# A sandwich block on one core: the first feed-forward tile's projection and layer norms made inside the last attention head

## The chip, the cores and the metric

One core of one Trainium2 chip runs the whole program. The metric is the device time of one execution in microseconds; of the kernel before, three runs are given, and their median is the number to compare with.

## The reference, cut to what matters

x is 4096 rows of 256 in float32. A causal attention of 16 heads of 16 columns is followed by a gated feed-forward net with 1024 hidden columns, both with a layer norm (no scale or shift) around them:

```python
x = x + layernorm(attn(layernorm(x)))        # attn ends with out @ w_o + b_o
x = x + layernorm(ffn(layernorm(x)))
# ffn(x): h = silu(x @ w1.T * s1) * (x @ w2.T * s2)
#         h = gelu(h @ h1.T * sh1); h = gelu(h @ h2.T * sh2); h @ w3.T * s3
# layernorm(x): (x - mean) / sqrt(var + 1e-5)
```

## The kernel before, in words

The program has three stages, each a block at whose end all engines meet. The first makes queries, keys and values and leaves them in DRAM and in `v_all`. The second, `attend` (from line 471), runs the 16 heads, written out one after the other. The third, `feed_forward` (from line 914), works on 8 tiles of 512 rows in the order 4, 5, 6, 7, 0, 1, 2, 3 (`ffn_tile`, line 878).

**A head** is 36 quads (`NQ`) of four score tiles of 128 keys by 512 queries. For each quad TensorE makes the scores (line 807) and takes the row maxima off (line 816), ScalarE makes exponentials (line 645), GpSimd masks those on the diagonal (line 612), and one quad later TensorE sums the values (`values`, line 761, products in line 776) in one PSUM bank. The four columns of a quad walk through different query tiles: from quad 20 on, the tile that the feed-forward stage takes first (tile 4) has all its keys. Its rows are copied out by ScalarE (`copy_out`, line 624) and stored by SP (line 465 the rows, line 467 the weight sums). Between the scores, TensorE and VectorE make the next head's row maxima ("side units", lines 742 to 758); in the last head these end early, and three PSUM banks (4 to 6) are free from then on. Each head's queries and keys lie in one of two pairs of stacks; the last head uses pair 1, so pair 0 is free in it.

**The end of the last head.** SP's queue holds, in order: the last weight's load (`h2`, line 567), the stores of the head before, the loads of the row maxima (line 529), and behind `heads_written_out` the store of tile 4's rows of head 15, a wait for that store, and `load_attention` (line 890): two DMAs for the 256 attention rows (line 894) and 16 broadcasts for the heads' weight sums (line 897). VectorE checks the weights' low bits (`check_weights`, line 687), then waits for those loads, takes the reciprocal of the sums (line 700) and multiplies (line 701, `normalise_first`). TensorE, behind the scores of quad 35, turns the result of the check (line 834) and projects tile 4's rows by `w_o` (line 909, 16 products into banks 4 and 5); then come the values of quads 34 and 35. ScalarE's last copy (line 628) ends the stage. VectorE has meanwhile written `exact` (`set_exact`, line 704).

**The start of the feed-forward stage.** TensorE reads `exact` into a register (line 1180) and releases VectorE. VectorE does `front` for the first tile (line 1092): bias add (line 1096), statistics (lines 1065, 1069, 1071), square root on ScalarE (line 1010), reciprocal (line 1074), normalise (line 1076), add x (line 1103), and statistics, root and normalise once more. TensorE transposes the rows (`turn`, line 1194), ScalarE copies the high half (`copy_xh`, line 1019), VectorE subtracts it for the low half (`front_low`, line 1113). Then a branch on `exact` (line 1291) chooses between the tiles written out with fast products and a loop with exact ones. The products of a tile are in line 1207 (gate stage and two hidden layers) and line 1269 (`w3`). For every later tile, the front is made inside the tile before, with waits of VectorE on loads that SP issues early in that tile (line 977); the reciprocal of its weight sums is line 1089, behind the gate stage.

Of the kernel before, what the change touches and what calls it, by code (L numbers as in the profile page):

```python
# [26 lines left out]
P = 128  # L27
S = 4096
# [326 lines left out]
COPIES = CB + 1  # L355
LATER = CB * CB * NT
# [113 lines left out]

def attend(nc, io, qk_d, v_all, attn_d, den_d, raw_d, weights, consts, front, exact, ident, causal, stacks,
           values_sb, stored, qk_stored, v_done, ps):
# [5 lines left out]
    with ExitStack() as ctx:  # L478
# [11 lines left out]
        bits_one = sb("bits_one", [1, 1])  # L490

        raw_moved = sem("raw_moved")
        w_loaded = {n: sem("loaded_" + n) for n in weights}
        ffn_loaded, front_loaded, front_done = sem("ffn_loaded"), sem("front_loaded"), sem("front_done")
        stack_loaded, doubled = [sem(f"stack_loaded{n}") for n in range(2)], sem("doubled")
# [23 lines left out]
        with nc.Block() as block:  # L519

            @block.sync
            def _(sp):
# [34 lines left out]
                def head(h, u):  # L557
# [37 lines left out]
                load_attention(sp, attn_d, den_d, front, ffn_tile(0), front_loaded)  # L595
# [27 lines left out]
            def _(act):  # L623
# [24 lines left out]
                heads_written_out(head)  # L648
                copy_out(H - 1, 1, slice(0, P), NQ)

            @block.vector
            def _(dve):
# [84 lines left out]
                normalise_first(chain)  # L737
                set_exact(chain)

            @block.tensor  # L740
            def _(pe):
# [39 lines left out]
                def head(h, u):  # L781
# [75 lines left out]
                heads_written_out(head)  # L857
                values(H - 1, 1, NQ - 1)
# [31 lines left out]
def load_attention(sp, attn_d, den_d, front, j, loaded):  # L890

    cols = bass.ds(j * TOK, TOK)
    for k in range(KD):
        sp.dma_start(front["attn"][:, k], attn_d[k * P:(k + 1) * P, cols]).then_inc(loaded, 16)
    for h in range(H):
# [18 lines left out]
def feed_forward(nc, io, attn_d, den_d, weights, consts, front, exact, ident, stacks, values_sb, attn_stored, ps):  # L914
# [3 lines left out]
    with ExitStack() as ctx:  # L918
# [17 lines left out]
        a_h, a_l, b_h, b_l = (s_[:].rearrange("p (k n) -> p k n", k=FB) for pair in stacks for s_ in pair)  # L936
# [7 lines left out]
        first_link, link, end_link = sem("first_link"), sem("link"), sem("end_link")  # L944
# [7 lines left out]
        out_done, stored, passed = sem("out_done"), sem("stored"), sem("passed")  # L952
        BF, NF = 0, 4
# [19 lines left out]
        with nc.Block() as block:  # L973

            @block.sync
            def _(sp):
# [19 lines left out]
                sp.dma_start(xin[:], x_v[ffn_tile(0)]).then_inc(x_loaded, 16)  # L996
# [6 lines left out]
                sp.wait_ge(stored, 16 * NT + 16)  # L1003

            @block.scalar
            def _(act):
# [48 lines left out]
                sqrt_front(0, 0)  # L1055
                sqrt_front(0, 1)
# [330 lines left out]
```

## Time and profile before

| | us |
|---|---|
| median of 3 runs (2423.51 to 2425.12) | 2424.07 |
| the profiled execution, its own time | 2423.58 |
| its span in the trace | 2421.6 |
| TensorE busy in the span | 2370.3 (98%) |
| VectorE busy | 1902.8 (79%) |
| ScalarE busy | 1417.9 (59%) |
| GpSimd busy | 159.1 (7%) |

All times in the rows are microseconds from the span's start. PE is TensorE, PEld its weight loads, DVE VectorE, ACT ScalarE, POOL GpSimd, SP the engine whose queue issues the DMAs; a q behind a name means the engine's sequencer. Ends of matmuls are modelled, so a busy TensorE need not be at its peak. The granted clock is a share of full speed: 1.00 is 2.4 GHz, 0.50 is 1.2 GHz.

### The profile page before, as it was taken

How to read it: one execution, taken by the hardware profiler on the slowest of the kernel's cores; microseconds unless marked ns; L12 is line 12 of the kernel's file. 1: busy time of each engine (PE TensorE's matmuls, PEld its weight loads, DVE VectorE, ACT ScalarE, POOL GpSimd, SP SyncE). 2: the span in 40 equal slices, each digit the busy share in tenths (PEclk: the TensorE clock that was granted, in tenths of full speed). 3: DMA queues.
4: the chain of work that ended last, by engine and by line, in shares of the span. 5: the costliest groups of instructions: out<-in, count | busy, mean ns of one | idle time of the engine just before them, and what ended most of it. 6: DMA issues, size and time to landing. Idle time of an engine off the chain costs nothing. (4 is left out here: it accounts for less than half of the span.)

```text
span 2421.6 us, 41960 instructions
## 1 busy us (share of the span) xinstructions
PE 2370.3 (98%) x15170; PEld 1377.2 (57%) x15170; DVE 1902.8 (79%) x4321; ACT 1417.9 (59%) x2776; POOL 159.1 (7%) x538
## 2 busy tenths in 40 slices
PE   8899999999999999999999999999799999999998
PEld 5544444444444444444444444444488888888887
DVE  6699898898898988988989889886556557556653
ACT  2207777777777777777777777778523333333341
POOL 1000100101101001001010010010100000000000
PEclk9859999999999999999999999999899999999999
DMA  5767314124043141240330422402110011001000
GB/s 187 233 209 196 56 21 76 27 50 76 4 73 56 22 76 32 45 76 9 68 65 12 76 37 40 76 19 76 40 27 10 26 36 36 9 27 35 10 1 18
DMA packets 52461, 137.19 MB, mean 57 GB/s; under 512 B 13296, under 2 KB 28144, under 8 KB 43632
## 3 DMA queue, kind: packets, MB, share of 16 engines
q1 hardware_dynamic: 52256, 134.52, 24.3%
q8 instruction: 121, 1.98, 0.4%
q14 instruction: 84, 0.69, 0.1%
HBM read 72.86 MB, written 36.96 MB: 45 GB/s over the span
## 5 line engine op out<-in xcount | busy, mean ns | idle before, releaser
L669 DVE TENSOR_REDUCE a_part_max<-ps 128x1 f32<-128x512 f32 (+3 forms) x2176 | 1273.2, 636 | 143.9 <-PE ps L751 136.8
L645 ACT ACTIVATE a_probs<-ps 128x512 f32<-128x512 f32 (+3 forms) x2304 | 1113.0, 568 | 450.6 <-PE ps L816 447.9
L751 PE MATMUL ps<-k_stack,q_stack 64*128 64x512 f32 (+3 forms) x2304 | 882.5, 438 | 10.1 <-DMA qk_parts<-p_hi 7.3
L816 PE MATMUL ps<-a_row_max,a_ones 33*128 33x512 f32 (+3 forms) x2304 | 758.3, 401 | 0.0
L807 PE MATMUL ps<-q_stack,k_stack 64*128 64x512 f32 (+3 forms) x2304 | 744.0, 406 | 3.5 <-DMA a_row_max<-a_neg_rows 3.5
L807 PEld LDWEIGHTS ps<-q_stack,k_stack 64*128 64x128 f32 x2304 | 372.4, 186 | 481.6 <-ACT a_probs L645 442.8
L776 PE MATMUL ps<-a_probs,v_all 128*32 128x512 f32 (+2 forms) x4608 | 592.8, 569 | 0.2
L751 PEld LDWEIGHTS ps<-k_stack,q_stack 64*128 64x128 f32 x2304 | 421.1, 190 | 214.0 <-DVE a_part_max L669 150.1
L816 PEld LDWEIGHTS ps<-a_row_max,a_ones 33*128 33x128 f32 x2304 | 408.8, 185 | 20.2 <-issue 6.2
L1207 PE MATMUL ps<-q_stack,ffn_h 128*128 128x512 f32 x1024 | 400.7, 391 | 0.0
L1207 PE MATMUL ps<-k_stack,ffn_h 128*128 128x512 f32 x1024 | 398.7, 389 | 0.0
L612 POOL TENSOR_SCALAR_AFFINE_SELECT a_probs<-a_probs 128x128 f32<-128x128 f32 x512 | 147.3, 293 | 1455.4 <-ACT a_probs L645 1451.4
L1207 PEld LDWEIGHTS ps<-q_stack,ffn_h 128*128 128x128 f32 x1024 | 192.3, 188 | 40.0
L1207 PEld LDWEIGHTS ps<-k_stack,ffn_h 128*128 128x128 f32 x1024 | 192.2, 188 | 39.9
L1027 ACT ACTIVATE f_ring<-ps,ffn_h_s 128x512 f32<-128x512 f32 x128 | 85.0, 687 | 216.0 <-PE ps L1207 206.9
L1117 DVE CAST q_stack<-f_ring 128x512 fp32r<-128x512 f32 x128 | 54.3, 424 | 161.3 <-ACT f_ring L1027 161.3
L776 PEld LDWEIGHTS ps<-a_probs,v_all 128*32 128x32 f32 x4608 | 90.9, 108 | 138.7 <-ACT a_probs L645 90.2
L674 DVE CUSTOM_DVE_ANT_0 ps<-ps,causal 128x128 f32<-128x128 f32 x512 | 142.7, 300 | 0.0
L1148 DVE SCALAR_TENSOR_TENSOR f_ring<-ps,ffn_w_s,f_ring 128x512 f32<-128x512 f32 x64 | 47.5, 750 | 90.4 <-ACT f_ring L1047 53.1
L1207 PE MATMUL ps<-f_xh,ffn_w 128*128 128x512 f32 x256 | 102.2, 399 | 2.1 <-DVE f_xl L1113 2.1
L1207 PE MATMUL ps<-f_xl,ffn_w 128*128 128x512 f32 x256 | 101.9, 398 | 0.0
L1118 DVE TENSOR_TENSOR k_stack<-f_ring,q_stack 128x512 fp32r<-128x512 f32 x128 | 88.6, 692 | 4.4
(84 smaller groups left out, 1246.1 us busy)
## 6 DMA issues: line engine op xcount, KB each, us to landing
k_stack<-qk_parts SPq DMA_DIRECT2D x120, 128.0 KB, 4.8
q_stack<-qk_parts SPq DMA_DIRECT2D x120, 128.0 KB, 6.1
q_stack<-q_stack SPq DMA_DIRECT2D x30, 512.0 KB, 4.2
k_stack<-k_stack SPq DMA_DIRECT2D x30, 512.0 KB, 6.6
qk_parts<-p_hi SPq DMA_DIRECT2D x8, 1024.0 KB, 4.5
qk_parts<-p_lo SPq DMA_DIRECT2D x8, 1024.0 KB, 7.5
ffn_h<-raw_h SPq DMA_DIRECT2D x2, 4096.0 KB, 14.3
p_xin<-in_x SPq DMA_DIRECT2D x8, 512.0 KB, 8.7
```

The source lines that it names most:

```text
L612: nc.gpsimd.affine_select(out=cols, in_=cols, compare_op=ALU.is_ge, fill=0.0, base=0, pattern=[[1, P]], channel_multiplier=-1).then_inc(ma ...
L645: nc.scalar.activation(probs[:, n % N_PROBS, c0:TOK], ps[:, PSUM_SCORES + n % N_SCORES, c0:TOK], ACT.Exp, scale=SCALE).then_inc(probs_made, 1)
L669: last = nc.vector.tensor_reduce(part_max[:, sb_, t0 // TOK:t0 // TOK + 1], ps[:, bank, col:col + w - on], AX.X, ALU.max)
L674: last = nc.vector.tensor_tensor_reduce(out=block_, in0=block_, in1=causal[:], scale=1.0, scalar=LOWEST, op0=ALU.add, op1=ALU.max, accum_o ...
L751: mm = nc.tensor.matmul(ps[:, bank, col:col + w], q_st[rows, sb_ * P:(sb_ + 1) * P], k_st[rows, t0:t0 + w], start=True, stop=True)
L776: mm = nc.tensor.matmul(ps[c * Q4:(c + 1) * Q4, PSUM_OUT, c0:TOK], v_all[:, h * HV + kb * VW:h * HV + kb * VW + Q4], probs[:, (g * CB + i) ...
L807: nc.tensor.matmul(ps[:, PSUM_SCORES + n % N_SCORES, c0:TOK], k_st[rows, kb * P:(kb + 1) * P], q_st[rows, j * TOK + c0:(j + 1) * TOK], sta ...
L816: nc.tensor.matmul(ps[:, PSUM_SCORES + n % N_SCORES, c0:TOK], ones[low], row_max[low, half * 2 + j % 2, c0:TOK], start=False, stop=True).t ...
L1027: nc.scalar.activation(ring[:, (FB + n) % N_RING], ps[:, BF + m % NF], ACT.Gelu, scale=scales[:, m:m + 1]).then_inc(gelu_done, 1)
L1117: chain.link(nc.vector.tensor_copy(dst_h, src))
L1118: nc.vector.tensor_tensor(dst_l, src, dst_h.bitcast(F32), ALU.subtract).then_inc(split_done, 1)
L1207: mm = nc.tensor.matmul(ps[:, bank], as_(w[:, k, m * P:(m + 1) * P]), as_(part[:, k]), start=(k == 0 and part is hi), stop=(k == w[:].shap ...
```

## The change

For the first feed-forward tile, the output projection is made behind the scores of quad 26 of the last head, and VectorE goes through both layer norms while the head's last quads run. Rows and sums of heads 0 to 14 are loaded early in the last head, those of head 15 behind its store; reciprocal and product are made in two halves of the columns. The inverse root is made by VectorE itself: a seed by a shift and a subtraction on the bits, and three Newton steps of four operations. TensorE transposes ahead of its last value product, ScalarE and VectorE make the two halves in the head's end. The rows lie in the space of the free stacks (y, x and x2 in `q_stack0`, the halves in `k_stack0`), so the feed-forward stage uses the stacks in the other order, and GpSimd copies x2 to its place at the start of that stage. `load_attention` is given the heads to load, and issues one DMA for the rows of each half of the columns that they touch, and one for each head's sums.

```diff
 LATER_QUADS = CB * NT
...
+PROJECT_AT = 26
+NEWTON_STEPS = 3
...
+def opening_views(stacks, rows):
+    k_st = stacks[0][1]
+    turned = lambda n: k_st[:, n * KD * TOK:(n + 1) * KD * TOK].rearrange("p (k n) -> p k n", k=KD)
+    return {"xh": turned(0), "xl": turned(1)} | {name: t[:] for name, t in rows.items()}
...
@@ attend, sync @@
                         hold(sp, values_made, h * NQ, passed)
                         load_weight("h2")
+                        sp.dma_start(opening["xin"], x_tiles(io["x"])[ffn_tile(0)]).then_inc(x0_loaded, 16)
...
                     load_rows(1, side_index(h, own))
...
+                    if h == H - 1:
+                        sp.wait_ge(stored[0], 16 * STORES * H)
+                        load_attention(sp, attn_d, den_d, front, ffn_tile(0), front_loaded, range(H - 1))
...
                 store(H - 1, 0, [CB - 1], 1)
                 sp.wait_ge(stored[0], 16 * (STORES * H + 2))
-                load_attention(sp, attn_d, den_d, front, ffn_tile(0), front_loaded)
+                load_attention(sp, attn_d, den_d, front, ffn_tile(0), rest_loaded, [H - 1])
                 store(H - 1, 0, range(CB - 1), CB)
...
@@ attend, scalar @@
                 heads_written_out(head)
+                act.wait_ge(turned0, 1)
+                for k in range(KD):
+                    nc.scalar.activation(opening["xh"][:, k], ps[:, PSUM_PROJ + k], ACT.Copy).then_inc(high0_done, 1)
                 copy_out(H - 1, 1, slice(0, P), NQ)
...
@@ attend, vector @@
-                def normalise_first(chain):
-                    dve.wait_ge(front_loaded, 16 * ATTENTION_LOADS)
-                    chain.link(nc.vector.reciprocal(front["den"][:], front["den"][:]))
-                    nc.vector.tensor_tensor(front["attn"][:], front["attn"][:], front["den"][:], ALU.mult
+                def normalise_first(chain, k):
+                    chain.link(nc.vector.reciprocal(front["den"][:, k], front["den"][:, k]))
+                    nc.vector.tensor_tensor(front["attn"][:, k], front["attn"][:, k], front["den"][:, k], ALU.mult
                                             ).then_inc(front_done, 1)
+
+                def inverse_root(chain):
+                    halved = nc.vector.tensor_scalar(seed0[:], var0[:].bitcast(I32), 1, None, ALU.logical_shift_right)
+                    chain.link(halved)
+                    chain.link(nc.vector.tensor_scalar(rstd0[:].bitcast(I32), seed0[:], -1.0, float(0x5f3759df),
+                                                       ALU.mult, ALU.add))
+                    for _ in range(NEWTON_STEPS):
+                        chain.link(nc.vector.tensor_tensor(step0[:], rstd0[:], rstd0[:], ALU.mult))
+                        chain.link(nc.vector.tensor_tensor(step0[:], step0[:], var0[:], ALU.mult))
+                        chain.link(nc.vector.tensor_scalar(step0[:], step0[:], -0.5, 1.5, ALU.mult, ALU.add))
+                        chain.link(nc.vector.tensor_tensor(rstd0[:], rstd0[:], step0[:], ALU.mult))
+
+                def layer_norm(chain, dst, src):
+                    for c in range(CB):
+                        last = nc.vector.bn_stats(stats0[:, c], src[:, c])
+                    chain.link(last)
+                    for c in range(CB):
+                        last = nc.vector.bn_aggr(mv0[:, c], stats0[:, c])
+                    chain.link(last)
+                    chain.link(nc.vector.tensor_scalar(var0[:], mv0[:, :, 1], EPS, None, ALU.add))
+                    inverse_root(chain)
+                    for c in range(CB):
+                        last = nc.vector.tensor_scalar(dst[:, c], src[:, c], mv0[:, c, 0:1], rstd0[:, c:c + 1],
+                                                       ALU.subtract, ALU.mult)
+                    return last
+
+                def open_first(chain):
+                    y, xin, x2 = opening["y"], opening["xin"], opening["x2"]
+                    bo = consts["b_o"][:].unsqueeze(1).to_broadcast([P, 2, D])
+                    for b in range(N_PROJ):
+                        dve.wait_ge(proj0_made, b + 1)
+                        last = nc.vector.tensor_tensor(y[:, 2 * b:2 * b + 2],
+                                                       ps[:, PSUM_PROJ + b].rearrange("p (c d) -> p c d", c=2), bo,
+                                                       ALU.add)
+                        last.then_inc(proj0_read, 1)
+                    dve.wait_ge(proj0_read, N_PROJ)
+                    chain.link(layer_norm(chain, y, y))
+                    dve.wait_ge(x0_loaded, 16)
+                    chain.link(nc.vector.tensor_tensor(x2, xin, y, ALU.add))
+                    layer_norm(chain, y, x2).then_inc(normed0, 1)
+
+                def low_first():
+                    for k in range(KD):
+                        dve.wait_ge(high0_done, k + 1)
+                        nc.vector.tensor_tensor(opening["xl"][:, k], ps[:, PSUM_PROJ + k],
+                                                opening["xh"][:, k].bitcast(F32), ALU.subtract)
...
                 check_weights(chain)
-                normalise_first(chain)
+                dve.wait_ge(front_loaded, 16 * (ATTENTION_LOADS - 1))
+                normalise_first(chain, 0)
+                dve.wait_ge(rest_loaded, 2 * 16)
+                normalise_first(chain, 1)
+                open_first(chain)
                 set_exact(chain)
+                low_first()
...
@@ attend, tensor @@
+                        if is_last(h) and g == PROJECT_AT:
+                            pe.wait_ge(side_used, side_index(h, NU))
+                            pe.wait_ge(ffn_loaded, 16 * len(consts))
+                            pe.wait_ge(front_done, 2)
+                            for b in range(N_PROJ):
+                                project_out(nc, ps[:, PSUM_PROJ + b], b, front["attn"], consts["w_o"]
+                                            ).then_inc(proj0_made, 1)
                         if is_last(h) and g == NQ - 1:
-                            pe.wait_ge(side_used, side_index(h, NU))
                             pe.wait_ge(bits_made, 1)
...
-                            pe.wait_ge(ffn_loaded, 16 * len(consts))
-                            pe.wait_ge(front_done, 1)
-                            for b in range(N_PROJ):
-                                project_out(nc, ps[:, PSUM_PROJ + b], b, front["attn"], consts["w_o"])
...
                 heads_written_out(head)
+                pe.wait_ge(normed0, 1)
+                for k in range(KD):
+                    for c in range(CB):
+                        last = nc.tensor.transpose(ps[:, PSUM_PROJ + k, c * P:(c + 1) * P],
+                                                   opening["y"][:, c, k * P:(k + 1) * P], ident[:])
+                last.then_inc(turned0, 1)
                 values(H - 1, 1, NQ - 1)
...
@@ feed_forward @@
-        a_h, a_l, b_h, b_l = (s_[:].rearrange("p (k n) -> p k n", k=FB) for pair in stacks for s_ in pair)
+        b_h, b_l, a_h, a_l = (s_[:].rearrange("p (k n) -> p k n", k=FB) for pair in stacks for s_ in pair)
...
-                sp.dma_start(xin[:], x_v[ffn_tile(0)]).then_inc(x_loaded, 16)
+                sp.sem_inc(x_loaded, 16)
...
+            @block.gpsimd
+            def _(pool):
+                nc.gpsimd.tensor_copy(x2[:, 0], opening["x2"]).then_inc(x2_moved, 1)
...
-                sqrt_front(0, 0)
-                sqrt_front(0, 1)
-                copy_xh(0)
+                act.sem_inc(std_ready, 2)
+                act.sem_inc(xh_done, KD)
...
+                    if is_first(t):
+                        dve.wait_ge(x2_moved, 1)
                     for layer, (dst_h, dst_l) in enumerate(((b_h, b_l), (a_h, a_l))):
...
-                first = Chain(dve, first_link, 0)
-                front(0, 0, first)
-                front_low(0)
...
+                for passed_by, count in ((proj_used, NO), (x_read, 1), (var_ready, 2), (normed, 1), (xl_done, KD)):
+                    dve.sem_inc(passed_by, count)
...
-                            product(BF + n % NF, w, m, xh, xl)
+                            product(BF + n % NF, w, m, opening["xh"] if is_first(t) else xh,
+                                    opening["xl"] if is_first(t) else xl)
...
                 pe.sem_inc(proj_made, NO)
-                turn(0)
+                pe.sem_inc(xT_made, 1)
...
```

## Rows read from the trace of the kernel before

**Rows 1.** The page, busy tenths in 40 slices of the span: TensorE.
```profile
PE   8899999999999999999999999999799999999998
```

**Rows 2.** The chain of waits that ended last: start us, us, engine, tile, line.
```profile
1734.35 45.94 PE ps L1207 x192
...
1798.31 0.87 PE ps L1194 x8
...
1821.39 43.94 PE ps L1207 x192
```

**Rows 3.** Timeline around the stages' border: start us, us, engine, line, operation [idle before].
```profile
1712.94 0.38 PE L834 MATMUL ps<-ident,a_any_bits 128*1 128x128 f32 x2
...
1713.25 3.72 PE L909 MATMUL ps<-ffn_w_o,front_attn 128*128 128x256 f32 x16
1713.32 1.02 POOL L612 TENSOR_SCALAR_AFFINE_SELECT a_probs<-a_probs 128x128 f32<-128x128 f32 x4 [0.43 <-ACT a_probs L645]
...
1716.90 0.86 PE L776 MATMUL ps<-a_probs,v_all 128*32 128x256 f32 x16
1717.82 0.60 ACT L628 ACTIVATE values<-ps 128x512 f32<-128x512 f32 x1 [4.16 <-PE ps L776]
...
1719.61 1.29 DVE L1096 TENSOR_TENSOR f_y<-ps,ffn_b_o 128x512 f32<-128x512 f32 x2 [5.80 <-PEq L1180]
...
1728.85 1.38 DVE L1076 TENSOR_SCALAR f_y<-f_x,f_mv,f_rstd 128x256 f32<-128x256 f32 x4
...
1730.28 1.97 PE L1194 MATMUL ps<-ident,f_y 128*128 128x128 f32 x8 [12.53 <-DVE f_y L1076]
1732.29 1.09 ACT L1019 ACTIVATE f_xh<-ps 128x512 fp32r<-128x512 f32 x2 [3.69 <-PE ps L1194]
1732.92 1.29 DVE L1113 TENSOR_TENSOR f_xl<-ps,f_xh 128x512 fp32r<-128x512 f32 x2 [2.69 <-ACT f_xh L1019]
```

**Rows 4.** Stretches: length, busy PE, PEld, DVE, ACT, POOL; granted clock, DMA share, GB/s.
```profile
104.40:106.60 2.20, 0.00 (x0) 0.00 (x0) 0.73 (x2) 0.00 (x0) 0.00 (x0) 1.00 0.23 51
106.70:111.60 4.90, 0.00 (x0) 0.00 (x0) 0.30 (x1) 1.28 (x1) 2.40 (x4) 0.50 0.72 252
...
1717.80:1721.10 3.30, 0.00 (x0) 0.00 (x0) 1.45 (x3) 1.88 (x2) 0.00 (x0) 1.00 0.26 71
1721.20:1730.20 9.00, 0.00 (x0) 0.00 (x0) 7.96 (x29) 0.41 (x2) 0.00 (x0) 0.50 0.42 134
1734.40:1738.20 3.80, 3.80 (x9) 3.03 (x10) 0.00 (x0) 0.96 (x2) 0.00 (x0) 0.50 0.19 39
```

**Rows 5.** Timeline of TensorE in the last head: the values behind quad 26's scores.
```profile
1693.69 1.06 PE L776 MATMUL ps<-a_probs,v_all 128*32 128x512 f32 x8
```

**Rows 6.** Timelines of SP's queue and of VectorE: loading and dividing the attention rows.
```profile
1683.36 0.84 SPq L894 DMA_DIRECT2D front_attn<-attn_rows  x2
1684.24 8.23 SPq L897 DMA_DIRECT2D front_den<-weight_sums  x16
...
1693.92 6.55 DVE L700 RECIPROCAL front_den<-front_den 128x1024 f32<-128x1024 f32 x1 [16.09 <-DMA front_den<-weight_sums]
1700.51 1.23 DVE L701 TENSOR_TENSOR front_attn<-front_attn,front_den 128x1024 f32<-128x1024 f32 x1
```

**Rows 7.** Timeline of VectorE: two small operations, the second waiting for the first.
```profile
1649.71 0.17 DVE L657 CAST a_neg_pair<-a_neg_max 128x16 fp32r<-128x16 f32 x1
1649.92 0.17 DVE L658 TENSOR_TENSOR a_neg_pair<-a_neg_max,a_neg_pair 128x16 fp32r<-128x16 f32 x1
```

**Rows 8.** Timeline of GpSimd: the mask beside line 701's product.
```profile
1701.00 0.89 POOL L612 TENSOR_SCALAR_AFFINE_SELECT a_probs<-a_probs 128x128 f32<-128x128 f32 x1 [2.31 <-ACT a_probs L645]
```

**Rows 9.** Line 1291 on TensorE's sequencer, at either end of the tiles: ns min/median/max, starts.
```profile
L1291 PEldq COMPARE_BRANCH  x1: 78/78/78, 1730.3 to 1730.3; - x1
...
L1291 PEldq COMPARE_BRANCH  x1: 3841/3841/3841, 2409.9 to 2409.9; - x1
```

**Rows 10.** Timeline of VectorE: the first tile's reciprocal for the second tile's rows.
```profile
1753.39 6.55 DVE L1089 RECIPROCAL front_den<-front_den 128x1024 f32<-128x1024 f32 x1
```

More of the change, by code:

```diff
@@ L468, in store_values @@
                      values_sb[c * Q4 + DK:c * Q4 + DK + 1, half]).then_inc(stored[half], 16)
+def opening_views(stacks, rows):
+    k_st = stacks[0][1]
+    turned = lambda n: k_st[:, n * KD * TOK:(n + 1) * KD * TOK].rearrange("p (k n) -> p k n", k=KD)
+    return {"xh": turned(0), "xl": turned(1)} | {name: t[:] for name, t in rows.items()}
 def attend(nc, io, qk_d, v_all, attn_d, den_d, raw_d, weights, consts, front, exact, ident, causal, stacks,
-           values_sb, stored, qk_stored, v_done, ps):
+           values_sb, stored, qk_stored, v_done, opening, ps):
     with ExitStack() as ctx:
@@ L490, in attend @@
         bits_one = sb("bits_one", [1, 1])
+        stats0, mv0, var0 = sb("stats0", [P, CB, 6]), sb("mv0", [P, CB, 2]), sb("var0", [P, CB])
+        seed0, rstd0, step0 = sb("seed0", [P, CB], I32), sb("rstd0", [P, CB]), sb("step0", [P, CB])
         raw_moved = sem("raw_moved")
@@ L494, in attend @@
         ffn_loaded, front_loaded, front_done = sem("ffn_loaded"), sem("front_loaded"), sem("front_done")
+        rest_loaded, x0_loaded, proj0_made, proj0_read = (sem("rest_loaded"), sem("x0_loaded"), sem("proj0_made"),
+                                                          sem("proj0_read"))
+        normed0, turned0, high0_done = sem("normed0"), sem("turned0"), sem("high0_done")
         stack_loaded, doubled = [sem(f"stack_loaded{n}") for n in range(2)], sem("doubled")
@@ L887, with load_attention @@
 ATTENTION_LOADS = KD + H
-def load_attention(sp, attn_d, den_d, front, j, loaded):
+def load_attention(sp, attn_d, den_d, front, j, loaded, of=range(H)):
     cols = bass.ds(j * TOK, TOK)
     for k in range(KD):
-        sp.dma_start(front["attn"][:, k], attn_d[k * P:(k + 1) * P, cols]).then_inc(loaded, 16)
-    for h in range(H):
+        rows = [h * DK - k * P for h in of if h * DK // P == k]
+        if rows:
+            sp.dma_start(front["attn"][rows[0]:rows[-1] + DK, k],
+                         attn_d[k * P + rows[0]:k * P + rows[-1] + DK, cols]).then_inc(loaded, 16)
+    for h in of:
         at = h * DK % P
@@ L911, in project_out, with feed_forward @@
     return mm
-def feed_forward(nc, io, attn_d, den_d, weights, consts, front, exact, ident, stacks, values_sb, attn_stored, ps):
+def feed_forward(nc, io, attn_d, den_d, weights, consts, front, exact, ident, stacks, values_sb, attn_stored, opening,
+                 ps):
     with ExitStack() as ctx:
@@ L943, in feed_forward @@
         x_loaded, loaded = sem("x_loaded"), sem("loaded")
-        first_link, link, end_link = sem("first_link"), sem("link"), sem("end_link")
+        link, end_link = sem("link"), sem("end_link")
         attn_done, x_read, normed = sem("attn_done"), sem("x_read"), sem("normed")
@@ L952, in feed_forward @@
         out_done, stored, passed = sem("out_done"), sem("stored"), sem("passed")
+        x2_moved = sem("x2_moved")
         BF, NF = 0, 4
@@ L1168, in tile @@
                     assert not is_first(t) or chain.n == base + L_FRONT + L_FFN, chain.n - base
-                first = Chain(dve, first_link, 0)
-                front(0, 0, first)
-                front_low(0)
-                assert first.n + 1 == L_FRONT, first.n
+                for passed_by, count in ((proj_used, NO), (x_read, 1), (var_ready, 2), (normed, 1), (xl_done, KD)):
+                    dve.sem_inc(passed_by, count)
                 tiles(dve, tile)
@@ L1317, in build @@
         exact = ctx.enter_context(nc.sbuf_tensor("exact", [1, 1], I32))
-        stacks = [tuple(ctx.enter_context(nc.sbuf_tensor(f"{w}_stack{u}", [P, S], F32R)) for w in "qk")
-                  for u in range(2)]
+        with nc.sbuf_tensor("q_stack0", [P, S], F32R) as q_stack0:
+            pass
+        rows = {n: ctx.enter_context(nc.sbuf_tensor("opening_" + n, [P, CB, D], F32)) for n in ("y", "xin", "x2")}
+        ctx.enter_context(nc.sbuf_tensor("opening_rest", [P, CB, D], F32))
+        k_stack0, q_stack1, k_stack1 = (ctx.enter_context(nc.sbuf_tensor(n, [P, S], F32R))
+                                        for n in ("k_stack0", "q_stack1", "k_stack1"))
+        stacks = [(q_stack0, k_stack0), (q_stack1, k_stack1)]
+        opening = opening_views(stacks, rows)
         sem = lambda name: ctx.enter_context(nc.semaphore(name))
@@ L1339, in build @@
         attend(nc, io, qk_d, v_all, attn_d, den_d, raw_d, weights, consts, front, exact, ident, causal, stacks,
-               values_sb, stored, qk_stored, v_done, ps)
-        feed_forward(nc, io, attn_d, den_d, weights, consts, front, exact, ident, stacks, values_sb, stored, ps)
+               values_sb, stored, qk_stored, v_done, opening, ps)
+        feed_forward(nc, io, attn_d, den_d, weights, consts, front, exact, ident, stacks, values_sb, stored, opening, ps)
 def kernel(**inputs):
```

## The prediction, made before the changed kernel ran

> **What bounds the kernel now.** I read the page's slices first: TensorE is busy to nine tenths everywhere, except in one slice after seven tenths of the span that shows 7 [rows 1]. The chain of waits tells that apart: from there to the end it is TensorE alone, and the first tile's first three layers take 45.94 us where every later tile's take 43.94 [rows 2]. The timeline of that place shows the hole. TensorE ends attention's last value product at 1716.90 + 0.86 = 1717.76 and begins the first feed-forward product at 1734.35 [rows 2, 3]; in the 16.59 us between, it makes eight transposes and nothing else, while VectorE goes through the layer norms of one tile [rows 3]. The stretches give the clock: full until 1721.1, half from 1721.2, after 3.4 us without work, half still over the first 3.8 us of products [rows 4]. So up to 16.6 us of hole and 2.0 us of slow products could be won here, 0.77% of the time. Everywhere else TensorE sets the pace and the change touches nothing.
>
> **Part 1, the output projection moves forward, from the last quad to quad 26.** Its 16 products take from 1713.25 to 1716.90, 3.65 us of TensorE [rows 3], before as after: what follows quad 26 moves back by 3.65, and what followed the projection stays. Sum: 0. The new place is at 1693.69, where the values of quad 25 begin [rows 5]; the operands must be there. Now they are ready at 1700.51 + 1.23 = 1701.74 [rows 6], 8.05 us too late, so the change splits them. Heads 0 to 14 are loaded with 17 DMAs early in the last head, where SP has nothing else due; the sixteen broadcasts now cost 8.23 us, 0.51 each [rows 6]. Only two DMAs are left behind the last head's store. They go out from 1683.36; two at 0.51 end by 1684.4, and the reciprocal began 1.5 us after the last broadcast's issue ended (1693.92 against 1692.47), so VectorE starts at 1685.9. The reciprocal and the product of half the columns cost half of 6.55 + 1.23 = 3.9 us [rows 6], so the rows are ready at 1689.8, 3.9 us ahead of TensorE. Even if the first half were also done only from 1685 on, it would end at 1692.8, before 1693.69. Cost 0, hidden under quads 22 to 26; past 3.9 us every microsecond of delay is one of TensorE, and the queue behind that wait holds all scores and values.
>
> **Part 2, the layer norms move under the last nine quads.** TensorE ends the second bank at 1693.69 + 3.65 = 1697.34; VectorE ends its second bias add 0.03 + 0.69 later, at 1698.05 (two adds take 1.29 [rows 3]). Before, from the end of the second add (1720.90) to the last normalised row (1728.85 + 1.38 = 1730.23) passed 9.33 us [rows 3]. The square roots on ScalarE go; I do not credit them. Added are two Newton chains of 2 + 3 x 4 = 14 dependent operations on 128x4. No such chain is in the trace. The nearest rows are two dependent operations on 128x16: 0.17 each, started 0.21 apart [rows 7]. The bounds are 0.17 and half of a 128x1024 add's cost, 0.61; I take 0.21, as the row is of the same kind. That is 28 x 0.21 = 5.9 us, and the normalised rows stand at 1698.05 + 9.33 + 5.9 = 1713.3. TensorE comes for them at 1712.94 + 3.65 = 1716.59 (end of quad 35's scores), plus 0.31 for the bits' product, plus 0.45 for the values of quad 34 (half of 0.86), so at 1717.35 [rows 3]. Slack 4.0 us: cost 0 up to 0.35 us an operation; at 0.61 the chains take 17.1 us and TensorE waits 7.2.
> The two-input add over 128x1024 now runs beside GpSimd's masks. The one row of such a meeting shows a mask of 0.89 us, held until VectorE's 1.23 us product ended [rows 6, 8]; a mask held up to 1.2 us is needed a whole quad later, so 0, bound 1.2. The x load goes behind the last weight's load, early in the last head, and is used only behind the first layer norm: 0. GpSimd's copy of x2 has no row; a mask of 128 columns takes some 0.26 [rows 3], eight times that is 2.1 us, and it is first waited for behind the whole gate stage: 0.
>
> **Part 3, what stays on the path between the last scores and the first product.** In times of before:
> - transposes from 1717.35 at the full clock, 0.87 as in later tiles [rows 2] and not 1.97 [rows 3]: 1718.22. The last values after them need masks ending at 1714.34 + 3.65 = 1717.99 [rows 3]: covered, barely.
> - first high half on ScalarE 0.60, then two subtractions on VectorE, 1732.92 - 1732.29 = 0.63 and 1.29 [rows 3]: with one hand-off of 0.03, 1720.17. The copy of the values (0.60) runs on ScalarE beside it, behind 1.09 of halves: 1719.95, not last.
> - the end of the stage: the last copy of before ended at 1717.82 + 0.60 = 1718.42, and VectorE's add, freed by TensorE's read of the flag, began at 1719.61: 1.19 us [rows 3]. After: 1721.36.
> - the branch on the flag, 0.08 [rows 9], and the hand-off from VectorE's last subtraction to the first product, 0.14 (1734.35 - 1734.21 [rows 2, 3]): 1721.58.
> The first product starts at 1721.6 instead of 1734.35: **12.8 us** less.
> The clock: TensorE's idle time is now 1718.6 to 1721.6, 3.0 us. Two rows bound what follows: it was still full 3.3 us after the work ended at 1717.76, and elsewhere, after work that ended by 104.4, it was half from 106.7 on [rows 4]. So 3.0 us may or may not let it fall: gain 0 to 2.0. I take 0, as one idle stretch of only 2.3 us was enough.
> **Sum:** the profiled execution had 2423.58 (span 2421.6); less 12.8 is 2410.8. The median, 2424.07, is 0.49 above it; from it the change gives **2411.3**.
> Later tiles: SP loads tile 1's rows from the start of the stage: 8 stores and 19 DMAs at 0.51 and two waits of 1.5 from 1720.4 end at 1737.2; VectorE asks for them 19.0 us after the first product (1753.39 - 1734.35 [rows 10]), at 1740.6. Slack 3.4: 0.
>
> **A rule against it.** The branch on the flag took 0.08 us at 1730.30, but the next product started only at 1734.35, so up to 4.0 us of code loading may lie hidden behind what the transposes' results go through; the same line's branch at the end of the tiles took 3.84 [rows 9]. The sum goes by 0.08, the row of this branch itself; the other end is 3.8 more.
> The Trainium skill (Runtime: NRT & Kernel Launch, Instruction fetch mechanics) says that code is fetched ahead in sequence, and that a taken branch to code outside what is fetched must wait for it. By that rule, if the fast path is reached by a taken branch, the outcome is the second rival below; the 3.84 us at the other end agree with it.
>
> **The rivals.**
> 1. *Clock holds.* The shorter idle stretch doesn't let the clock fall: 2.0 us more, 2409.3. For it: the 3.3 us at the full clock after 1717.76 [rows 4]. Against: the 2.3 us.
> 2. *Code loading surfaces* behind the branch, or a wait of that size stands before the last values: 3.84 - 0.08 = 3.8 us back, 2415.1. For: the 3.84 us. Against: 0.08 at this branch.
> 3. *Half eaten at quad 26.* If splitting the loads shortens nothing, the rows come 8.05 us late and the clock falls under the wait (2.0): 2421.4, within 0.2%. Against: 3.9 us of slack.
> 4. *Slower.* The same wait, at quad 26 on the two late loads: it decides when they land over 3.9 + 12.8 - 2.0 = 14.7 us later than worked out, since TensorE then idles for as long as the hole did, at a low clock after. At 20 us late: 2411.3 + 16.1 + 2.0 = 2429.4. For it: everything of the last nine quads stands behind that one wait, and the place is 19.6 us earlier than now. Against: only two DMAs stand behind the store.
>
> **How the numbers follow.** Forecast 0.60, clock holds 0.19, code loading 0.12, half eaten 0.05, slower 0.04. A measurement of this kernel can tell about 0.2% (4.8 us) from no change. The first three are faster by more: 0.91; the fourth is the same, 0.05; the last 0.04. The range runs from the clock's case, less 0.8 for terms of 0.1 to 0.3 that may be counted twice, to the upper end of code loading: 2408.5 to 2415.5.
>
> **What would show it.** The output projection at quad 26 with no idle time ahead of it, and the transposes likewise; 3.0 us between the last value product and the first feed-forward product; the first tile's three layers at 45.9 if the clock fell and 43.9 if not. The forecast is wrong if TensorE waits for VectorE at quad 26 or at the transposes, if small operations start over 0.35 us apart, or if the idle stretch at the stage's border is over 5 us.

## The result, and the profile after

The changed kernel takes 2411.44 us (median of 6 runs, 2409.90 to 2412.76) against 2424.99 (6 runs, 2423.51 to 2426.85) for the kernel before: a ratio of 0.9944, 95% interval 0.9933 to 0.9955, some 13.6 us. The profiled executions stand at 2409.90 and 2423.58, with spans of 2408.2 and 2421.6, so 13.68 us apart.

On the page, TensorE's dip to 7 is gone:

```profile
PE   8899999999999999999999999999999999999998
```

The chain of waits of the changed kernel answers to [rows 2]. The first tile's first three layers start at 1721.48 and still take longer than a later tile's 43.94:

```profile
1721.48 45.43 PE ps L1300 x192
...
1807.99 43.94 PE ps L1300 x192
```

TensorE's timeline answers to [rows 3, 5]: the values of quad 20, the projection between two quads' values, then the bits' product, the transposes, the last values and the first feed-forward product.

```profile
1680.98 1.07 PE L852 MATMUL ps<-a_probs,v_all 128*32 128x512 f32 x8
...
1692.91 3.72 PE L996 MATMUL ps<-ffn_w_o,front_attn 128*128 128x256 f32 x16
1696.56 1.06 PE L852 MATMUL ps<-a_probs,v_all 128*32 128x512 f32 x8
...
1715.80 0.27 PE L916 MATMUL ps<-ident,a_any_bits 128*1 128x128 f32 x1
...
1716.55 1.09 PE L939 MATMUL ps<-ident,opening_y 128*128 128x128 f32 x8
1717.57 0.43 PE L852 MATMUL ps<-a_probs,v_all 128*32 128x128 f32 x8
1721.48 5.04 PE L1300 MATMUL ps<-k_stack,ffn_w 128*128 128x512 f32 x14 [3.49 <-issue]
```

Neither the projection nor the transposes have an idle time in brackets: TensorE waited for neither. The one bracket left is 3.49 at the border.

VectorE's timeline shows by how much the operands were early. The divided rows stand at 1689.85 + 0.69 = 1690.54 (TensorE: 1692.91), the normalised rows at 1709.99 + 1.38 = 1711.37 (TensorE: 1716.55). Ahead of it, SP's queue issues the last load that they wait for.

```profile
1682.93 0.42 SPq L984 DMA_DIRECT2D front_den<-weight_sums  x1
```

```profile
1686.46 3.35 DVE L721 RECIPROCAL front_den<-front_den 128x512 f32<-128x512 f32 x1 [5.43 <-DMA front_den<-weight_sums]
1689.85 0.69 DVE L722 TENSOR_TENSOR front_attn<-front_attn,front_den 128x512 f32<-128x512 f32 x1
...
1696.67 0.69 DVE L758 TENSOR_TENSOR opening_y<-ps,ffn_b_o 128x512 f32<-128x512 f32 x1 [1.03 <-PE ps L996]
...
1699.45 0.17 DVE L727 TENSOR_SCALAR a_seed<-a_var 128x4 int32<-128x4 int32 x1
...
1703.82 1.23 DVE L765 TENSOR_TENSOR opening_x<-opening_xin,opening_y 128x1024 f32<-128x1024 f32 x1
...
1709.99 1.38 DVE L748 TENSOR_SCALAR opening_y<-opening_x,a_mv,a_rstd 128x256 f32<-128x256 f32 x4
...
1718.38 1.29 DVE L772 TENSOR_TENSOR k_stack<-ps,k_stack 128x512 fp32r<-128x512 f32 x2 [1.70 <-ACT k_stack L670]
```

The stretches answer to [rows 4], with the same columns. The clock is still full over the 3.4 us without work and over the first 1.4 us of products; it is half, which is 1.2 GHz, from 1723.0, and full again from 1726.4.

```profile
1718.00:1721.40 3.40, 0.00 (x0) 0.00 (x0) 1.29 (x2) 2.53 (x4) 1.04 (x1) 1.00 0.06 15
1721.50:1722.90 1.40, 1.40 (x6) 1.18 (x7) 0.00 (x0) 0.22 (x1) 0.00 (x0) 1.00 0.26 63
1723.00:1726.30 3.30, 3.30 (x9) 2.55 (x8) 0.75 (x1) 0.95 (x2) 0.00 (x0) 0.50 0.15 16
1726.40:1730.00 3.60, 3.60 (x17) 2.96 (x16) 2.42 (x4) 1.97 (x5) 0.00 (x0) 1.00 0.98 338
```

To compare profiles I use two lengths. The *stretch* runs from the start of quad 20's values, ahead of all of TensorE's work that the change moves, to the first feed-forward product: 1734.35 - 1681.80 = 52.55 us before and 1721.48 - 1680.98 = 40.50 after. The *layers* are the chain's first row of 192 products. The 13.68 us are then 0.82 before quad 20 (not shown to be the change's: over the profiles of this study these values start anywhere from 1679.6 to 1683.1), 12.05 in the stretch, 0.51 in the layers and 0.28 outside the span (1.98 to 1.70), up to rounding.

### The profile page after: what moved, and what is told of

It reads as the page before. It is cut to its first block and busy times, and to the rows that moved or that the text cites. A ratio compares the mean times of both kernels' runs of the same rounds, so it can differ in the third digit from the quotient of the medians.

```text
span 2408.2 us, 41994 instructions
## 1 busy us (share of the span) xinstructions
PE 2368.2 (98%) x15170; PEld 1375.5 (57%) x15170; DVE 1908.0 (79%) x4349; ACT 1416.3 (59%) x2773; POOL 160.8 (7%) x539
## 3 DMA queue, kind: packets, MB, share of 16 engines
q8 instruction: 121, 1.98, 0.3%
## 5 line engine op out<-in xcount | busy, mean ns | idle before, releaser
L1300 PE MATMUL ps<-f_xh,ffn_w 128*128 128x512 f32 x224 | 88.4, 395 | 0.0
L1300 PE MATMUL ps<-f_xl,ffn_w 128*128 128x512 f32 x224 | 88.4, 394 | 0.0
## 6 DMA issues: line engine op xcount, KB each, us to landing
ffn_h<-raw_h SPq DMA_DIRECT2D x2, 4096.0 KB, 15.2
```

The costliest lines, as they stand in the source:

```text
L1300: mm = nc.tensor.matmul(ps[:, bank], as_(w[:, k, m * P:(m + 1) * P]), as_(part[:, k]), start=(k == 0 and part is hi), stop=(k == w[:].shap ...
```

## The experiments

Theory: the whole gain is the time that TensorE no longer idles at the border, and it depends on two slacks, the loads ahead of quad 26 and the layer norms ahead of the transposes. Rivals: the split of the loads does nothing, the place does nothing, the Newton steps cost or save something themselves, the clock is what counts. All runs beside each other:

| kernel | median us (range) | stretch | layers |
|---|---|---|---|
| before | 2424.99 (2423.51–2426.85) | 52.55 | 45.94 |
| changed | 2411.44 (2409.90–2412.76) | 40.50 | 45.43 |
| e1_unsplit | 2422.16 (2420.68–2423.52) | 51.24 | 43.77 |
| e2_project35 | 2425.98 (2425.00–2427.36) | 55.10 | 45.78 |
| e3_newton6 | 2412.45 (2411.75–2413.26) | 40.47 | 46.31 |
| e4_newton9 | 2417.57 (2417.35–2420.31) | 46.51 | 46.43 |
| e5_project24 | 2411.10 (2410.86–2413.17) | 41.00 | 45.41 |
| e6_root_act | 2418.72 (2417.44–2421.66) | 47.99 | 45.41 |
| e7_turn_late | 2413.91 (2410.75–2416.47) | 42.02 | 46.11 |
| e8_fill | 2412.26 (2410.80–2412.59) | 42.58 | 43.58 |
| e9_fill3 | 2409.32 (2408.34–2410.49) | 40.50 | 43.78 |
| e10_fill_pairs | 2409.78 (2408.94–2411.31) | 40.05 | 43.76 |
| e11_again (changed, unaltered) | 2412.67 (2410.61–2413.33) | 40.50 | 46.35 |

Stretch and layers are read from one profiled execution of each kernel. The kernel before, run beside them, had medians of 2424.98 (e1 to e4), 2424.36 (e5 to e8) and 2424.90 (e9 to e11). The changed kernel itself, run on two occasions, has medians 1.2 apart; a smaller difference between kernels of different occasions says nothing.

**Loads not split (e1_unsplit).**

```diff
-    if h == H - 1: load_attention(..., front_loaded, range(H - 1))
-    load_attention(..., rest_loaded, [H - 1])
+    load_attention(..., front_loaded)
-    normalise_first(chain, 0); dve.wait_ge(rest_loaded, 2 * 16); normalise_first(chain, 1)
+    normalise_first(chain)        # 128x1024, behind all 18 loads
-    pe.wait_ge(front_done, 2)
+    pe.wait_ge(front_done, 1)
```

> Edit: the attention rows of all 16 heads are loaded behind the last head's store, as before the change, and divided in one piece; the projection stays at quad 26. My theory (the split of the loads is what lets the projection move): the divided rows are ready at about 1701 instead of 1690.5, TensorE comes to the projection at 1692.9 and waits 8.1 us; the clock falls under that wait, which costs up to 2.0 more: 2411.4 + 8 to 10 = 2419.5 to 2421.5. Rival (TensorE's queue has slack behind quad 26, or the exponentials catch up): less than 4 us more, under 2415.5.

Timelines of VectorE and TensorE in this kernel:

```profile
1695.17 6.55 DVE L719 RECIPROCAL front_den<-front_den 128x1024 f32<-128x1024 f32 x1 [16.00 <-DMA front_den<-weight_sums]
1701.76 1.22 DVE L720 TENSOR_TENSOR front_attn<-front_attn,front_den 128x1024 f32<-128x1024 f32 x1
```

```profile
1703.13 6.39 PE L991 MATMUL ps<-ffn_w_o,front_attn 128*128 128x256 f32 x16 [8.01 <-DVE front_attn L720]
...
1734.37 0.93 PE L1295 MATMUL ps<-k_stack,ffn_w 128*128 128x512 f32 x3 [3.48 <-DVEq L1261]
```

Its stretches around the wait:

```profile
1695.20:1698.30 3.10, 0.00 (x0) 0.00 (x0) 3.10 (x1) 0.92 (x3) 0.29 (x1) 1.00 0.00 0
1698.40:1703.10 4.70, 0.00 (x0) 0.00 (x1) 4.55 (x2) 0.00 (x0) 0.00 (x0) 0.50 0.00 0
1703.20:1708.50 5.30, 5.30 (x13) 4.22 (x14) 0.69 (x1) 0.00 (x0) 0.00 (x0) 0.50 0.00 0
```

The wait is 8.01 and the clock falls under it, so the projection takes 6.39 instead of 3.72: 8.0 + 2.7 = 10.7, and the stretch grew by 10.74. The split, of the loads and of the division together, is worth most of the change: without it the median is 2422.16, 0.7 above the expected end. The edit undoes both at once, and the rows show the parts: counted from quad 20's values (1683.13 here), the last reciprocal starts after 12.04 us instead of 5.48, and from there to the product's end pass 7.81 us instead of 4.08. So the early loads bring 6.6 us and the two halves 3.7, of which some 2.3 are left over as slack. This is the third rival's case; it had 2421.4.

**The projection where it was, at quad 35 (e2_project35).**

```diff
-PROJECT_AT = 26
+PROJECT_AT = 35
```

> Edit: the projection of the first feed-forward tile moves back from quad 26 to quad 35; layer norms with Newton steps, transposes and halves stay in the head. My theory (the gain is the layer norms' 14 us under quads 27 to 35, and nothing else): they are exposed again between the projection and the transposes; the normalised rows stand at about 1730.6, the first feed-forward product comes at about 1736.4 instead of 1721.5, and the clock is low as before the change: 2411.4 + 15.4 = 2426.8, a little slower than the kernel before. Rival (the gain comes from leaving out the square roots' round trips and the hand-offs at the start of the stage): it stays under 2418.

VectorE and TensorE:

```profile
1730.59 1.38 DVE L748 TENSOR_SCALAR opening_y<-opening_x,a_mv,a_rstd 128x256 f32<-128x256 f32 x4
```

```profile
1732.03 1.97 PE L939 MATMUL ps<-ident,opening_y 128*128 128x128 f32 x8 [13.84 <-DVE opening_y L748]
```

With all the rest of the change in place, TensorE again waits for the layer norms, 13.84 us where before it was 12.53 [rows 3], and the transposes run at half clock again. The gain is the place, not the Newton steps: the median is back at 2425.98 (2426.8 expected). The stretch is 14.6 us longer than the changed kernel's. That and the 10.7 us of e1_unsplit are not to be added: without the place the split gains nothing, and without the split the place gains 2.8 us (2424.98 to 2422.16).

**Longer chains (e3_newton6, e4_newton9).**

```diff
-NEWTON_STEPS = 3
+NEWTON_STEPS = 6      # e4_newton9: 9
```

> Edit: six Newton steps instead of three, 24 dependent operations on 128x4 more. My theory: at 0.20 us each they take 4.8 us, and the normalised rows, which now stand 5.2 us before TensorE comes for them, still stand in time: no change, 2411.4 within 1. Rival (VectorE's small two-input operations hold GpSimd's masks, and so TensorE): 1 to 5 us more.

> Edit: nine Newton steps instead of three, 48 dependent operations on 128x4 more. My theory: 9.6 us at 0.20 each, 4.4 us beyond the slack of 5.2: TensorE waits 4.4 us ahead of the transposes, the clock falls earlier and the transposes run partly at half speed: 2411.4 + 4.4 to 6 = 2415.8 to 2417.4. Rival (VectorE is hidden altogether, some other wait ends last at the border): no change.

VectorE's last normalised rows with six steps, and TensorE's transposes with nine:

```profile
1716.82 1.38 DVE L748 TENSOR_SCALAR opening_y<-opening_x,a_mv,a_rstd 128x256 f32<-128x256 f32 x4
```

```profile
1722.30 1.97 PE L939 MATMUL ps<-ident,opening_y 128*128 128x128 f32 x8 [5.06 <-DVE opening_y L748]
```

Six steps end at 1718.20, and the transposes start at 1718.26 with no wait: the slack is just used up, and the time moves by 1.0, within what can be told. Nine steps wait 5.06 us where 4.4 were expected, and the median rises by 6.1, 0.2 above the expected end. The slack of some 5 us is real, and past it VectorE's time is TensorE's.

**Two quads earlier (e5_project24).**

```diff
-PROJECT_AT = 26
+PROJECT_AT = 24
```

> Edit: the projection moves from quad 26 to quad 24, 5.1 us earlier. My theory: the divided rows stand at 1690.5, TensorE comes at 1687.9 and waits 2.7 us with all scores behind it, and gets nothing back for it, as the layer norms were hidden anyway: 2411.4 + 2.7 = 2414.1, up to 2.0 more if the clock falls under the wait. Rival (ScalarE and VectorE make up for it): no change.

SP's queue, VectorE and TensorE:

```profile
1683.47 0.42 SPq L984 DMA_DIRECT2D front_den<-weight_sums  x1
```

```profile
1685.28 3.35 DVE L721 RECIPROCAL front_den<-front_den 128x512 f32<-128x512 f32 x1 [3.74 <-DMA front_den<-weight_sums]
```

```profile
1689.51 3.69 PE L996 MATMUL ps<-ffn_w_o,front_attn 128*128 128x256 f32 x16 [1.05 <-DVE front_attn L722]
```

A miss: the wait is 1.05, not 2.7, the stretch grew by only 0.50, and the median did not rise. The last load landed 1.8 us after its issue at 1683.47, where in the changed kernel's profile it took 3.5 (1682.93 to 1686.46); with that landing the wait would have been some 2.8 (an estimate: 1.05 + 3.53 - 1.81). About half of the wait was made up in the next quads; by what was not shown (ScalarE may catch up during such a wait).

So the slack at quad 26 is not one number. In the eleven profiles with the split, VectorE's reciprocal starts 1.8 to 2.0 us after that load's issue in five (e3, e4, e5, e6, e9) and 3.0 to 3.6 us in the six others, the changed kernel's among them. With the projection at quad 26, the rows are then 3.9 to 4.1 us ahead of TensorE in the first case and 2.3 to 2.6 in the second.

**The roots on ScalarE (e6_root_act).**

```diff
-    inverse_root(chain)
+    dve.wait_ge(std0_ready, n); reciprocal(rstd0, step0)
+ROOTS_AT = (29, 32)   # ScalarE, ahead of these quads in the last head:
+    act.wait_ge(var0_ready, n); activation(step0, var0, ACT.Sqrt).then_inc(std0_ready, 1)
```

> Edit: no Newton steps; the two square roots go to ScalarE, between its exponentials ahead of quads 29 and 32 of the last head, with a reciprocal on VectorE. My theory: each costs ScalarE two table loads of 1.28 us and 0.2 for the root, 2.8 us, of which its idle time of 0.4 to 0.6 us a quad takes a part; TensorE waits for score banks: 2.0 to 2.5 us each, 2415.4 to 2416.4. Rival (ScalarE has room in the last head, Newton steps were not needed): no change, or 0.5 less.

ScalarE and TensorE:

```profile
1702.63 1.28 ACT L661 ACT_TABLE_LOAD   x1
...
1704.76 1.28 ACT L669 ACT_TABLE_LOAD   x1
...
1713.94 1.28 ACT L661 ACT_TABLE_LOAD   x1
...
1716.26 1.28 ACT L669 ACT_TABLE_LOAD   x1 [0.82 <-PE ps L901]
```

```profile
1704.80 1.07 PE L861 MATMUL ps<-a_probs,v_all 128*32 128x512 f32 x8 [1.40 <-ACT values L649]
...
1706.60 0.58 PE L892 MATMUL ps<-q_stack,k_stack 64*128 64x256 f32 x1 [0.74 <-ACT a_probs L669]
```

One stretch of it:

```profile
1706.70:1716.80 10.10, 10.10 (x40) 4.70 (x40) 3.57 (x15) 7.06 (x14) 1.05 (x3) 0.50 0.00 0
```

The direction was right and the size was not: 2418.72, 2.3 above the expected end, the stretch 7.5 us longer. Four table loads of 1.28 are 5.1; what was not counted is that TensorE's stops of 1.40 and 0.74 us were followed by ten microseconds at half clock. The Newton steps pay at this place, where ScalarE's exponentials would have to change tables for a root: they are worth some 7 us against this version, which still stands 5.6 below the kernel before. Other places for the roots were not tried.

**The transposes and halves back in the feed-forward stage (e7_turn_late).**

```diff
-    transposes, high and low halves in the last head (opening["xh"], opening["xl"])
+    turn(0, opening["y"]); copy_xh(0); front_low(0)     # in feed_forward
```

> Edit: the transposes and the two halves go back to the start of the feed-forward stage, behind the flag; projection and layer norms stay in the head. My theory: the stage before ends about 2 us sooner, and the transposes, halves and their hand-offs stand on the path again behind the border: the first product comes 0.5 to 2.6 us later (less if the clock stays full), 2412 to 2414. Rival (the meeting of the engines at the border hides nothing, each hand-off adds): 4 us or more.

TensorE:

```profile
1718.27 1.26 PE L1279 MATMUL ps<-ident,opening_y 128*128 128x128 f32 x8 [1.87 <-DVEq L1257]
```

The stretch grew by 1.52 and the median by 2.5, to 2413.91, inside the expected 2412 to 2414; its five runs scatter over 5.7 us, and the profiled one is the fastest. By this profile the transposes and halves made early carry 1.5 of the 12.05 us; the rest goes with the hidden layer norms (e2_project35).

**Keeping TensorE at work over the border (e8_fill, e9_fill3).** Both add products that nobody reads, behind the last values and again ahead of the read of the flag.

```diff
+FILL = 6                       # e9_fill3: 3
     values(H - 1, 1, NQ - 1)
+    for n in range(FILL): nc.tensor.matmul(ps[:, PSUM_SCORES, 0:D], ident[:], consts["w_o"][:, 0], ...)
...
+    for n in range(FILL): nc.tensor.matmul(ps[:, BF, 0:D], ident[:], wo[:, 0], ...)
     flag = pe.value_load(exact ...
```

> Edit: twelve products whose results nobody reads, six behind the last values and six at the start of the feed-forward stage ahead of the flag's read, each 128x128 by 128x256. My theory (the 1.5 us that the first tile's first three layers take over later tiles' 43.9 is the clock): the idle stretch is cut, the clock stays full, and those layers take 43.9: 2411.4 - 1.5 = 2409.9. Rival (TensorE reads the flag only when its products are through, or the fall comes all the same): 0 to 1.5 us more.

> Edit: as the run with twelve products that nobody reads, but three behind the last values and three ahead of the flag's read, as each took 0.47 us and the twelve ran past the meeting of the engines and past the flag. My theory (the clock is worth 1.5 us): the first product comes as in the changed kernel, the clock stays full and the first tile's three layers take 43.9: 2411.4 - 1.5 = 2409.9. Rival (the products delay the border by as much as the clock gives): no change.

With six fills, TensorE's timeline and then the chain of waits:

```profile
1719.91 2.86 PE L945 MATMUL ps<-ffn_w_o,ident 128*128 128x256 f32 x12
1723.07 2.83 PE L1277 MATMUL ps<-ffn_w_o,ident 128*128 128x256 f32 x12 [0.30 <-PEq L535]
```

```profile
1725.90 43.58 PE ps L1305 x192
```

With three fills, the same two views:

```profile
1717.88 1.56 PE L945 MATMUL ps<-ffn_w_o,ident 128*128 128x256 f32 x6
1719.93 1.53 PE L1277 MATMUL ps<-ffn_w_o,ident 128*128 128x256 f32 x6 [0.49 <-PEq L535]
```

```profile
1721.47 43.78 PE ps L1305 x192
```

The chain of the changed kernel, run once more beside them (e11_again):

```profile
1723.33 46.35 PE ps L1300 x192
```

Six fills take 2.86 and 2.83 us, 0.47 each, twice what I had counted; each product shows as two records (x12 for six). They ran past the point where the engines meet and moved the first product back by 2.1 us. The layers fell to 43.58, so the clock's part held, but it was all given back: the median, 2412.26, is a miss, 0.9 above even the rival's upper end. With three, the first product stays where it was (stretch 40.50) and the layers take 43.78. The median is 2409.32 against 2412.67 for the unaltered kernel beside it, and the ranges don't overlap; the layers account for 46.35 - 43.78 = 2.57 of the 3.35. The ratio to the kernel before is 0.9937 (0.9923 to 0.9951). With the next run, this is the fastest version found.

**Halves by pairs (e10_fill_pairs).**

```diff
-    last.then_inc(turned0, 1)            # once, behind all eight transposes
+    last.then_inc(turned0, 1)            # behind each four; two fills there, three ahead of the flag
-    act.wait_ge(turned0, 1)
+    act.wait_ge(turned0, k + 1)
```

> Edit: two products that nobody reads behind the last values and three ahead of the flag's read, and each half of the columns goes to ScalarE and VectorE as soon as its own four transposes are through. My theory: the border's last work is VectorE's second subtraction, which comes 0.4 to 0.6 us sooner; with the full clock 2411.4 - 2.0 = 2409.4. Rival (ScalarE's copy of the values ends last instead): no more than the run with three and three.

The stretch is 0.45 shorter, 40.05, as the theory had it; the median, 2409.78, can't be told from e9_fill3's.

> The changed kernel once more, on the chip of the two runs beside it. Both theories: 2411.4 within 1; the stretch from quad 20's values to the first feed-forward product as in its first profile, 40.5 us, while the time from the start to quad 20 may differ by 1 to 3 us from execution to execution.

The repeat has the same stretch, 40.50, with layers of 46.35 instead of 45.43: in these two profiles the border's length is steady and the clock's price is not. Its median, 2412.67, is 1.2 above the first, a little outside the 1 that was expected.

## Why the prediction was right, and where its terms were off

**Part 1, the projection at quad 26, cost 0: right, with less slack in this profile.** The projection takes 3.65 us from its start to the next values' start (1692.91 to 1696.56), as before, and TensorE did not wait. Its "16 products" are sixteen records of eight products, two for each, as the fills show; the step goes by their time, so its sum stands. The rows were ready 2.4 us ahead of TensorE, not 3.9: VectorE started 3.1 us after the end of the last load's issue (1683.35 to 1686.46), where the step took 1.5 from [rows 6]. In e3, e4, e6 and e9 the slack was the 3.9 to 4.1 that the step had. e1_unsplit bears out the 8.05 us by which the unsplit rows come late (8.01).

**Part 2, the layer norms, cost 0: right.** Most Newton operations took 0.16 to 0.17 (a few up to 0.24) and started some 0.20 apart (forecast 0.21, between bounds of 0.17 and 0.61), and the slack was 5.2 us, not 4.0: from the second add's end to the last normalised row passed 14.0 us (1697.36 to 1711.37) where the step had 9.33 + 5.9 = 15.2, with the roots' round trips to ScalarE still in its 9.33. The squeeze of e3 and e4 places the edge where those numbers put it. The mask beside VectorE's add was held up, within the bound. GpSimd's timeline has that mask and the copy of x2:

```profile
1703.86 1.33 POOL L631 TENSOR_SCALAR_AFFINE_SELECT a_probs<-a_probs 128x128 f32<-128x128 f32 x1 [2.31 <-ACT a_probs L664]
...
1719.95 1.04 POOL L1097 COPY f_x<-opening_x 128x1024 f32<-128x1024 f32 x1 [2.75 <-POOLq L534]
```

The mask, some 0.26 elsewhere [rows 3], took 1.33 from 1703.86 and ended within 0.14 of the add (1703.82 + 1.23 = 1705.05): the price was 1.1, near the bound of 1.2, and nothing waited for it. The Trainium skill (SBUF — State Buffer, SBUF: two separate sides) says that a VectorE operation with two SBUF inputs and a GpSimd operation that reads SBUF exclude each other for the whole of whichever starts first; the 1.33 agrees. The copy took 1.04 where I had estimated 2.1.

**Part 3, the border: the mechanism right, the sum 0.7 too small.** Counted from quad 20's values, the forecast has the first product at 1721.58 - 1681.80 = 39.78; measured was 40.50, so the gain there is 12.05 and not 12.8. Of the 0.72, the start of the transposes has 0.02. The transposes took 1.09 where the step had 0.87; VectorE began 0.71 behind ScalarE's first half (1717.67 to 1718.38) where it had 0.63; and from the last subtraction's end (1718.38 + 1.29 = 1719.67) to the product passed 1.81 where it had 1.19 + 0.08 + 0.14 = 1.41. The halves on ScalarE, and the end of the flag's read on TensorE's sequencer:

```profile
1717.67 1.08 ACT L670 ACTIVATE k_stack<-ps 128x512 fp32r<-128x512 f32 x2 [1.15 <-PE ps L939]
```

```profile
L1273 PEldq SEQ_ASSERT  x1: 32/32/32, 1720.8 to 1720.8; - x1
```

The flag is read by 1720.8, as the 1.19 would have it, but the branch starts at 1721.1: the step had nothing between them, where a semaphore is now increased (1720.9). Before, that time lay under TensorE's wait for the transposes' results. The idle stretch is 3.49 us where the forecast had 3.0.

That the median still agrees to 0.14 us is partly luck. The forecast started from the median of three runs, 2424.07; over six runs it is 2424.99, and 12.8 less than that is 2412.2. Between the profiles, the 0.7 that the border falls short is made up by 0.51 in the layers, which the forecast left as they were, and by 0.82 + 0.28 ahead of quad 20 and outside the span.

**The clock: fell, as forecast, but at a lower price here.** The step took the whole 2.0 us as lost; in the profile 45.43 - 43.94 = 1.49 were, since the fall came only 1.5 us after the products began. In the repeat, with the same 3.49 us of idle time, the clock had fallen 1.3 us ahead of the products, and the price was 46.35 - 43.94 = 2.41. Its stretches over the idle time (1719.84 to 1723.33) and the first products:

```profile
1719.90:1721.80 1.90, 0.00 (x0) 0.00 (x0) 1.29 (x2) 1.20 (x3) 0.00 (x0) 1.00 0.03 9
1722.00:1723.20 1.20, 0.00 (x0) 0.00 (x0) 0.00 (x0) 1.20 (x1) 0.84 (x1) 0.50 0.12 29
1723.40:1728.20 4.80, 4.80 (x12) 3.75 (x13) 0.75 (x1) 0.69 (x1) 0.00 (x0) 0.50 0.19 37
```

So the 2.3 us that the step set against the first rival were a fair sign. They were not a whole idle stretch, though: TensorE had no work up to 111.6 there [rows 4], and the clock fell 2.3 us into it. The first rival (clock holds) did not happen in the changed kernel; it did in e1_unsplit at the same idle time, and e9_fill3 gives its time, 2409.32, by keeping TensorE at work.

**The second rival, code loading,** did not surface. The branch of the tiles' line on TensorE's sequencer, which answers to [rows 9]:

```profile
L1385 PEldq COMPARE_BRANCH  x1: 78/78/78, 1721.1 to 1721.1; - x1
```

It takes 78 ns, and the first product follows at 1721.48, some 0.3 us behind it, where the 3.84 us of the rival would have put it past 1724. The Trainium skill (Runtime: NRT & Kernel Launch, Instruction fetch mechanics) has a wait behind a taken branch to code that was not fetched ahead; at this place no such wait is to be seen. Whether this branch counts as a taken one is not shown.

**The third and fourth rivals** need a wait at quad 26, and there was none; e1_unsplit shows that such a wait has the price that the third gave it, plus 0.7: the clock's part came to 2.7 us, in the slower projection, and not 2.0. The fourth rival's longer wait was not made.

## What to carry to other kernels

Work of the next stage pays when it goes under a stage that another engine bounds, but what decides is when its operands arrive: here the place gains 2.8 us without the split of loads and division, a small part of the diff, and some 13 with it. Work out the slack of each moved step and know which transfer it hangs on, because that slack varies (2.3 to 4.1 us for the same step). If a hole of a few microseconds in TensorE's work can't be closed, try a few short products in it, counted with their measured length, so that those ahead of the engines' meeting end before it: here three and three kept the clock at full and six and six gave its gain back.

## What the runs showed of the hardware

The same idle time does not always cost the clock: with 3.3 to 3.5 us without work ahead of the first feed-forward product it fell in the changed kernel, e3, e5, e6 and e11, and held in e1_unsplit (3.48 us, layers of 43.77). What sets the two apart stays open. In the five where it fell, the price went with the time of the fall: some 2 us after TensorE's last work in e3 and e11 (layers of 46.31 and 46.35), about 5 in the changed kernel, e5 and e6 (45.43, 45.41, 45.41). Stops of only 1.40 and 0.74 us close together were followed by ten microseconds at half clock in e6_root_act. A float32 product of 128x128 by 128x256 takes 0.47 us at the full clock. The landing of one small load took 1.8 to 2.0 us in five profiles and 3.0 to 3.6 in six.
